# Conv3's bias on eight cores: copied into PSUM by ScalarE from group 5 on, instead of added by TensorE

## The chip, the cores and the metric

The kernel runs on all 8 cores of one Trainium2 chip, each with a share of the batch and no traffic between cores. The metric is the device time of the slowest core in microseconds. Runs of the kernel before: 159.82 to 160.11, median 160.01.

## What is computed

The reference, cut to what matters. `_bn(x, g, b, m, v)` is `g * (x - m) * rsqrt(v + 0.001) + b`; the grouped 3x3 convolution has 32 groups.

```python
def _L0_conv_ref(x, ...):
    identity = x
    h = conv(x, w1)                       # 1x1, 128 -> 64
    h = relu(_bn(h, g1, b1, m1, v1))
    h = conv(h, w2, feature_group_count=32)   # 3x3, 64 -> 64
    h = relu(_bn(h, g2, b2, m2, v2))
    h = conv(h, w3)                       # 1x1, 64 -> 128
    h = _bn(h, g3, b3, m3, v3)
    return relu(h + identity)

x = x + _L0_conv_ref(_ln_c(x), ...)       # layer norm over channels
t = _to_tokens(x)
t = t + _L0_ffn_ref(_ln_t(t), Wa, ba, Ws, bs)
```

x is 32 x 56 x 56 x 128 in fp32. `_L0_ffn_ref` decodes nibbles of each token, runs two small three-layer networks of 40 units, and adds one-hot digits to the token. The part that the change touches is the last batch norm: its scale is folded into conv3's weights, its shift (`b3 - m3 * scale`) is a vector of 128 output channels that is added to every token.

## The kernel before

Each core has 4 images, two pairs of two. A pair is cut into RING = 7 groups of 8 rows, so there are GROUPS = 14 groups of 896 tokens, 7 tiles (NJ) of 128 tokens by 128 channels. A group passes these stages, each one step of a loop over STEPS = 26 later than the one before, so that up to a dozen groups are in flight:

- statistics on VectorE (`stats1`, `moments`, `inverse`, with the root on ScalarE, `roots`), the scales on GpSimd (`scales`), the normalised tiles z on GpSimd (`normalise`, 4 tiles) and ScalarE (`normalise_act`, 3 tiles in two parts: two tiles, then one)
- `transpose` of z on TensorE, copied to SBUF by ScalarE (`zt_out`); `conv1`, its result to the ring `win` by ScalarE (`win_out`, two halves), rows copied by DMA (`copy_rows`, SyncE)
- `conv2`, three shifts; its result to `h2_sb` by ScalarE (`h2_out`)
- `conv3` into the PSUM tensor p3 (two banks); `residual` on VectorE adds p3 to z, then relu and x
- statistics of the result, `features` (VectorE), and the networks: `features`, `layer0`, `layer1`, `layer2`, `outputs` on TensorE, each followed by a copy on ScalarE (`ft_out`, `h0_out`, `h1_out`, `yt_out`); `base_pool` on GpSimd, `post` on VectorE, and the store.

Every engine has its own loop over the steps, with the order of the stages in a step written out by hand; `at(step - 5, GROUPS, conv3)` puts conv3 of group g in step g + 5. Engines wait for each other by semaphores with counts (`x1_steps` counts the two parts of `residual`: 2g - 1 means that the add of group g - 1 has read p3). An engine's queue is in order: what waits holds up all behind it.

In conv3 the tokens lie in two row halves (o = 0 and 1): partitions 0 to 63 of h2_sb hold one half of the group's tokens, 64 to 127 the other. Line 456 writes the bias with two matmuls, one for each bank of p3, that start the accumulation: a matrix of ones against `bias3`, whose 64 rows hold the shift split into three bf16 parts, broadcast along the tiles. They use the row halves of the array, 512 and 384 columns. Line 465 then adds the products, 6 matmuls of 64 rows by 128 and 2 of 64 by 64 columns of weights, which in fp32 are two passes each, so two records. `bias3` is made in the setup: `fold_conv3` (VectorE, step 4) prepares `diag` and `shift3`, `spread_conv3` (TensorE, step 3) spreads them over the partitions, `split_conv3` (VectorE, step 6) copies them out of p3.

```python
for o, lo, hi in ((0, 0, 512), (1, 512, NT)):
    rows = slice(CM * o, CM * o + CM)
    nc.tensor.matmul(p3[:, lo:hi]..., ones_bf[rows], bias3[rows, None, :].to_broadcast(...), start=True, stop=True, ...)
pe.wait_ge(h2_ready, g + 1)
```

## Time and profile before

| | |
|---|---|
| median of 3 runs | 160.01 us |
| the profiled execution's own time | 160.56 us |
| its span (slowest core, 6) | 158.7 us |
| spans of the 8 cores | 157.0 to 158.7 us |
| TensorE busy | 144.3 us, 91% |
| VectorE busy | 133.2 us, 84% |
| GpSimd busy | 116.0 us, 73% |
| ScalarE busy | 102.0 us, 64% |
| mean granted TensorE clock, core 6 | 0.988 |

The span runs from the first to the last instruction of the core; 1.9 us of the execution lie around it. PE is TensorE, DVE VectorE, ACT ScalarE, POOL GpSimd. Steps 9 to 14 are the full ones, 9.0 us each on core 6, from 51.6 to 105.6 us; steps 16 to 18 have conv2, conv3 and the networks, but no new groups on TensorE, 7.8 us each, from 113.7 to 137.2. Then follow the last groups' networks and stores.

### The profile page before, as it was taken

To read this page: it belongs to the slowest core of one execution; us is meant where nothing else is said; L and a number is where in the kernel's file an instruction comes from. 1 tells how busy PE (TensorE), PEld (TensorE's weight loads), DVE (VectorE), ACT (ScalarE), POOL (GpSimd) and SP (SyncE) were. 2 spreads that over 40 slices of the span, in tenths; PEclk is the share of its full clock that TensorE was granted. 3 is DMA by queue.
4 is the path that set the end of the run, shared out by engine and by line. 5 is a ranking of instruction groups with operands and counts; after the bars stand their busy time and mean duration, and the time that the engine had idled before them with its cause. 6 is when DMAs were issued, how large, how long until landed. Compare 5 with 4: busy or idle time off the path is not lost.

```text
span 158.7 us, 4016 instructions; the slowest of 8 cores (157.0 to 158.7 us)
## 1 busy us (share of the span) xinstructions
PE 144.3 (91%) x1281; PEld 89.2 (56%) x1281; DVE 133.2 (84%) x505; ACT 102.0 (64%) x214; POOL 116.0 (73%) x287
## 2 busy tenths in 40 slices
PE   7968979998689999999999999999999999987950
PEld 3424433455257584857667584857565656765720
DVE  0479787799999998998979998896989797799981
ACT  3038993658667788787878788787744444565720
POOL 8558742443824999898988999898969999985600
PEclk9999999999999999999999999999999999999995
DMA  4767636243270230626042710234021400004284
GB/s 134 142 191 228 166 123 179 61 116 77 103 174 4 49 120 5 167 116 165 14 81 100 269 26 0 63 156 134 4 52 57 178 0 4 0 4 202 89 345 175
DMA packets 6724, 16.95 MB, mean 107 GB/s; under 512 B 944, under 2 KB 2992, under 8 KB 6704
## 3 DMA queue, kind: packets, MB, share of 16 engines
q1 hardware_dynamic: 6560, 16.56, 34.9%
q8 instruction: 10, 0.16, 0.4%
q10 hardware_dynamic: 144, 0.15, 0.3%
q14 instruction: 10, 0.08, 0.2%
HBM read 7.13 MB, written 6.42 MB: 85 GB/s over the span
## 4 chain that ended last, share of the span: by engine, by line
PE 75%; DVE 6%; DMA 5%; ACT 5%; POOL 4%; issue 3%; SPq 1%; POOLq 0%; DVEq 0%; ACTq 0%
PE p L441 17%; PE pm L518 12%; PE p L465 9%; PE p L518 9%; PE p L416 7%; PE pt L397 6%; PE ph L505 5%; PE p L550 4%; DMA xo_sb<-x_dram 3%; POOL z_sb L907 3%; PE p L456 2%; DMA win<-win 2%; ACT zt_sb L675 1%; PE ph L482 1%; ACT win L689 1%
## 5 line engine op out<-in xcount | busy, mean ns | idle before, releaser
L893 POOL TENSOR_SCALAR xo_sb<-xo_sb,rs_sb 128x128 f32<-128x128 f32 x98 | 50.8, 531 | 0.2
L441 PE MATMUL p<-win,late_sb 128*32 128x448 f32 x336 | 34.3, 539 | 1.7 <-issue 1.3
L907 POOL TENSOR_SCALAR z_sb<-xo_sb,rs_sb 128x128 f32<-128x128 f32 x60 | 33.7, 572 | 2.7 <-POOL rs_sb L881 2.7
L877 POOL TENSOR_SCALAR rs_sb<-stats 128x14 f32<-128x14 f32 x19 | 5.0, 263 | 27.5 <-DVE rs_sb L1082 27.4
L732 ACT ACTIVATE h_sb<-ph 123x512 f32<-123x512 f32 (+1 forms) x38 | 19.8, 522 | 7.9 <-PE ph L505 7.6
L441 PEld LDWEIGHTS p<-win,late_sb 128*32 128x32 f32 x336 | 10.8, 109 | 20.9 <-issue 20.5
L689 ACT ACTIVATE win<-p,bn_bias,bn_scale 64x448 f32<-64x448 f32 x28 | 20.1, 719 | 2.9 <-PE p L416 2.4
L518 PE MATMUL pm<-h_sb,late_sb 123*126 123x256 f32 (+1 forms) x108 | 21.3, 336 | 0.0
L1026 DVE BATCH_NORM_STATS2 stats<-xo_sb 128x6 f32<-128x256 f32 x42 | 16.9, 417 | 5.2 <-DMA xo_sb<-x_dram 5.2
L712 ACT ACTIVATE z_sb<-xo_sb,rs_sb 128x128 f32<-128x128 f32 x38 | 17.2, 489 | 5.6 <-POOL rs_sb L881 5.3
L518 PEld LDWEIGHTS pm<-h_sb,late_sb 123*126 123x126 f32 x108 | 17.0, 188 | 3.6 <-issue 2.2
L1090 DVE TENSOR_TENSOR z_sb<-p,z_sb 128x896 f32<-128x896 f32 x14 | 15.2, 1084 | 3.8 <-PE p L465 3.7
L465 PE MATMUL p<-w_sb,h_sb 64*128 64x128 f32 (+1 forms) x224 | 17.4, 277 | 0.0
L699 ACT ACTIVATE h_sb<-p,bn_bias,bn_scale 128x448 f32<-128x448 f32 x14 | 10.1, 724 | 10.1 <-PE p L441 10.1
L1034 DVE BATCH_NORM_STATS2 stats<-xo_sb 128x6 f32<-128x256 f32 x42 | 16.1, 417 | 0.1
L1095 DVE SCALAR_TENSOR_TENSOR xo_sb<-z_sb,xo_sb 128x896 f32<-128x896 f32 x14 | 15.5, 1109 | 0.3
L518 PE MATMUL p<-h_sb,late_sb 123*126 123x256 f32 x56 | 15.0, 390 | 0.9 <-ACT yt_sb L752 0.9
L465 PEld LDWEIGHTS p<-w_sb,h_sb 64*128 64x128 f32 (+1 forms) x224 | 14.7, 174 | 1.7
L397 PE MATMUL pt<-early_sb,z_sb 128*128 128x128 f32 x98 | 13.7, 280 | 1.9 <-POOL z_sb L907 1.9
L416 PE MATMUL p<-zt_sb,early_sb 128*32 128x448 f32 x112 | 13.4, 551 | 1.7 <-ACT zt_sb L675 1.4
L505 PE MATMUL ph<-ft_sb,l_sb 96*123 96x256 bf16 (+1 forms) x76 | 13.8, 263 | 0.8 <-ACT h_sb L732 0.7
L397 PEld LDWEIGHTS pt<-early_sb,z_sb 128*128 128x128 f32 x98 | 10.5, 141 | 6.5 <-issue 4.3
(109 smaller groups left out, 250.8 us busy)
## 6 DMA issues: line engine op xcount, KB each, us to landing
out_dram<-xo_sb SPq DMA_DIRECT2D x14, 448.0 KB, 2.6
xo_sb<-x_dram SPq DMA_DIRECT2D x13, 448.0 KB, 4.1
win<-win SPq DMA_DIRECT2D x24, 114.0 KB, 2.3
late_sb<-late_dram SPq DMA_DIRECT2D x1, 544.0 KB, 5.6
win<-win SPq DMA_DIRECT2D x4, 85.5 KB, 2.2
xo_sb<-x_dram SPq DMA_DIRECT2D x1, 256.0 KB, 3.6
xo_sb<-x_dram SPq DMA_DIRECT2D x1, 192.0 KB, 5.3
early_sb<-early_dram ACTq DMA_DIRECT2D x1, 145.0 KB, 3.8
```

The source lines that it names most:

```text
L397: last = nc.tensor.transpose(pt[:, P * j:P * j + P], z_sb[:, v, j], ident)
L416: last = nc.tensor.matmul(p1[32 * b:32 * b + 32, 0:NH].rearrange("p (j a) -> p j a", j=NJ), w1_sb[:, HALF * h:HALF * h + HALF], zt_sb[:, v ...
L441: last = nc.tensor.matmul(p2[32 * b:32 * b + 32, 0:NH].rearrange("p (k a) -> p k a", k=NK), v2_sb[:, h, dx + 1, HALF * o:HALF * o + HALF], ...
L465: last = nc.tensor.matmul(p3[lo - P * j:hi - P * j, P * j:P * j + P], h2_sb[rows, lo - NH * o:hi - NH * o], w3_sb[rows], start=False, stop ...
L505: last = nc.tensor.matmul(layer0_bank(g, c)[0:UNITS * U0, n * p:n * p + n], l0_sb[:, c, p], ft_sb[:, g % 2, lo:lo + n], start=True, stop=True)
L518: last = nc.tensor.matmul(layer1_rows(g, c), l1_sb[:, p], h0_sb[:, c, n * p:n * p + n], start=(p == 0), stop=(p == 1))
L689: nc.scalar.activation(dst, p1[block, 0:NH].rearrange("p (a k) -> p k a", k=NK), ACT.Relu, scale=bn_scale[block, BN_SCALE1 + h:BN_SCALE1 + ...
L712: last = nc.scalar.activation(z_sb[:, v, j], x_sb[:, v, j], ACT.Identity, scale=rs_sb[:, v, 0, j:j + 1], bias=rs_sb[:, v, 1, j:j + 1])
L732: nc.scalar.activation(h0_sb[:, c, 0:n], layer0_bank(g, c)[0:UNITS * U0, 0:n], ACT.Relu).then_inc(h0_ready, 1)
L893: last = nc.gpsimd.tensor_scalar(o_sb[:, v, j], o_sb[:, v, j], rs_sb[:, w, 2, NJ + j:NJ + j + 1], rs_sb[:, w, 1, NJ + j:NJ + j + 1], ALU.m ...
L907: last = nc.gpsimd.tensor_scalar(z_sb[:, v, j], x_sb[:, v, j], rs_sb[:, v, 0, j:j + 1], rs_sb[:, v, 1, j:j + 1], ALU.mult, ALU.add)
L1026: nc.vector.bn_stats(stats[:, v, 2 * i:2 * i + 2].rearrange("p t s -> p (t s)"), x_sb[:, v, 2 * i:2 * i + 2].rearrange("p t c -> p c t"))
```

## The change

From group 5 on (`BIAS_COPIED`), ScalarE copies a wide fp32 bias, `bias3_wide`, 128 partitions by 128 channels, broadcast over the 7 tiles, into all 896 columns of p3 (`bias_out`), ahead of `h2_out` in its queue, once the add of the group before has read p3. Conv3 waits for this copy (`bias3_ready`) and issues its products alone, which add to it. Groups 0 to 4 keep the bias matmuls. The third z tile of ScalarE moves: for groups 8 and later it is written with the other two, a step's end earlier, instead of behind `win_out`, where `bias_out` now stands. The setup makes the wide bias: `diag_shift` on VectorE, one more fp32 matmul, and one more copy out of p3.

```diff
--- before.py
+++ after.py
@@ -148,6 +148,8 @@
         shift3 = sb("shift3", [P, NO, CM], BF16)
         shift3_rest = sb("shift3_rest", [P, 1])
         bias3 = sb("bias3", [P, C], BF16)
+        diag_shift = sb("diag_shift", [P, C])
+        bias3_wide = sb("bias3_wide", [P, C])
         w3_sb = sb("w3_sb", [P, C])
         l0_part = sb("l0_part", [FB, 3, 2 * 2 * U0], BF16)
         l0_rest = sb("l0_rest", [FB, 2 * 2 * U0])
@@ -234,6 +236,7 @@
         c2_psum = sem("c2_psum")
         h2_ready = sem("h2_ready")
         c3_psum = sem("c3_psum")
+        bias3_ready = sem("bias3_ready")
         x1_steps = sem("x1_steps")
         feat_steps = sem("feat_steps")
         open_steps = sem("open_steps")
@@ -252,8 +255,9 @@
         post_steps = [sem(f"post_steps{n}") for n in range(2)]
 
 
-        BN3_DIAG = 7
-        CONV3_SETUP = BN3_DIAG + 2
+        BN3_DIAG = 8
+        CONV3_SETUP = BN3_DIAG + 3
+        BIAS_COPIED = 5
         N_SETUP = CONV3_SETUP + 8 + UNITS + 2
         N_BN = 5
         N_CLEARED = 8
@@ -379,6 +383,7 @@
 
                     pe.wait_ge(setup_steps, BN3_DIAG)
                     nc.tensor.matmul(p3[:, 0:C], ones[:], diag[:], start=True, stop=True)
+                    nc.tensor.matmul(p3[:, C:2 * C], ones[:], diag_shift[:], start=True, stop=True)
                     nc.tensor.matmul(p3[:, 512:512 + C], shift3[:].rearrange("p o n -> p (o n)"), ident_bf[:], start=True, stop=True).then_inc(bn3_psum, 1)
 
                 def transpose(g):
@@ -449,9 +454,11 @@
 
                     if g == 0:
                         pe.wait_ge(setup_steps, CONV3_SETUP)
-                    if g >= 1:
+                    if g >= BIAS_COPIED:
+                        pe.wait_ge(bias3_ready, g - BIAS_COPIED + 1)
+                    elif g >= 1:
                         pe.wait_ge(x1_steps, 2 * g - 1)
-                    for o, lo, hi in ((0, 0, 512), (1, 512, NT)):
+                    for o, lo, hi in ((0, 0, 512), (1, 512, NT)) if g < BIAS_COPIED else ():
                         rows = slice(CM * o, CM * o + CM)
                         nc.tensor.matmul(p3[:, lo:hi].rearrange("p (j c) -> p j c", c=C), ones_bf[rows],
                                          bias3[rows, None, :].to_broadcast([CM, (hi - lo) // C, C]), start=True, stop=True, skip_group_check=True)
@@ -701,6 +708,13 @@
                                          scale=bn_scale[:, BN_SCALE2:BN_SCALE2 + 1],
                                          bias=bn_bias[:, BN_SCALE2:BN_SCALE2 + 1]).then_inc(h2_ready, 1)
 
+                def bias_out(g):
+
+                    if g < BIAS_COPIED:
+                        return
+                    act.wait_ge(x1_steps, 2 * g - 1)
+                    nc.scalar.copy(p3[:, 0:NT].rearrange("p (j c) -> p j c", c=C), bias3_wide[:, None, :].to_broadcast([P, NJ, C])).then_inc(bias3_ready, 1)
+
                 def normalise_act(g, part):
 
                     v = g % RING
@@ -768,11 +782,13 @@
                         at(step - 2, GROUPS, zt_out)
                         if step == FILLED - 1:
                             at(step - 1, GROUPS + BEHIND, roots)
+                        at(step - 5, GROUPS, bias_out)
                         at(step - 5, GROUPS, h2_out)
                     elif step == FIRST_FEATURES:
                         at(step - 3, GROUPS, win_out, 0)
                         at(step - 3, GROUPS, win_out, 1)
                         at(step - 2, GROUPS, normalise_act, 1)
+                        at(step - 5, GROUPS, bias_out)
                         at(step - 5, GROUPS, h2_out)
                         at(step - 8, GROUPS, ft_out)
                         at(step - 2, GROUPS, zt_out)
@@ -789,7 +805,9 @@
                         at(step - 8, GROUPS, ft_out)
                         at(step - 3, GROUPS, win_out, 0)
                         at(step - 3, GROUPS, win_out, 1)
-                        at(step - 2, GROUPS, normalise_act, 1)
+                        if step <= FIRST_FEATURES + 1:
+                            at(step - 2, GROUPS, normalise_act, 1)
+                        at(step - 5, GROUPS, bias_out)
                         at(step - 5, GROUPS, h2_out)
                         at(step - 1, GROUPS + BEHIND, roots)
                         at(step - 9, GROUPS, yt_out)
@@ -799,12 +817,15 @@
                         at(step - 8, GROUPS, h1_out, 0)
                         at(step - 8, GROUPS, h0_out, 2)
                         at(step - 1, GROUPS, normalise_act, 0)
+                        if step > FIRST_FEATURES:
+                            at(step - 1, GROUPS, normalise_act, 1)
                         if step < LAST_ROWS - 1:
                             at(step - 8, GROUPS, h1_out, 1)
                     elif step < LAST_CONV:
                         at(step - 8, GROUPS, ft_out)
                         at(step - 3, GROUPS, win_out, 0)
                         at(step - 3, GROUPS, win_out, 1)
+                        at(step - 5, GROUPS, bias_out)
                         at(step - 5, GROUPS, h2_out)
                         at(step - 1, GROUPS + BEHIND, roots)
                         at(step - 9, GROUPS, h1_out, 1)
@@ -976,6 +997,7 @@
                     nc.vector.tensor_copy(shift3[:, :, 1], shift3_rest[:].to_broadcast([P, NO])).then_inc(setup_steps, 1)
                     dve.wait_ge(setup_steps, 6)
                     nc.vector.tensor_tensor(shift3[:, :, 2], shift3_rest[:].to_broadcast([P, NO]), shift3[:, :, 1], ALU.subtract).then_inc(setup_steps, 1)
+                    nc.vector.tensor_scalar(diag_shift[:], ident, shift, None, ALU.mult).then_inc(setup_steps, 1)
 
                 def split_conv3(_):
 
@@ -983,6 +1005,7 @@
                     dve.wait_ge(bn3_psum, 1)
                     nc.vector.tensor_tensor(w3_sb[:], w3_raw, p3[:, 0:C], ALU.mult).then_inc(setup_steps, 1)
                     nc.vector.tensor_copy(bias3[:], p3[:, 512:512 + C]).then_inc(setup_steps, 1)
+                    nc.vector.tensor_copy(bias3_wide[:], p3[:, C:2 * C]).then_inc(setup_steps, 1)
 
                 def split_layer0(_):
```

TensorE's order around conv3, in a full step, before (L550 is `layer2`, L397 `transpose`, L505 `layer0`, L456 the bias matmuls, L465 conv3's products):

```order
L550 MATMUL p1<-h1_sb,late_sb 32x128 x5
L397 MATMUL pt<-early_sb,z_sb 128x128 x7
L505 MATMUL ph0<-ft_sb,l0_sb 123x256 x2
L456 MATMUL p3<-bias3,ones_bf 128x512
L456 MATMUL p3<-bias3,ones_bf 128x384
L465 MATMUL p3<-w3_sb,h2_sb 128x128 x6
L465 MATMUL p3<-w3_sb,h2_sb 64x128 x2
L505 MATMUL ph0<-ft_sb,l0_sb 123x256 x2
```

and the same place after, for groups 5 and later (the lines are 7 further down in the changed file):

```order
L557 MATMUL p1<-h1_sb,late_sb 32x128 x5
L402 MATMUL pt<-early_sb,z_sb 128x128 x7
L512 MATMUL ph0<-ft_sb,l0_sb 123x256 x2
L472 MATMUL p3<-w3_sb,h2_sb 128x128 x6
L472 MATMUL p3<-w3_sb,h2_sb 64x128 x2
L512 MATMUL ph0<-ft_sb,l0_sb 123x256 x2
```

The two bias matmuls are gone; conv3's products follow those of `layer0`. ScalarE's order from the end of one full step into the next, before (L712 `normalise_act`, L744 `h1_out`, L723 `ft_out`, L689 `win_out`, L699 `h2_out`, L758 `roots`, L752 `yt_out`, L732 `h0_out`, L675 `zt_out`):

```order
L712 ACTIVATE z_sb<-xo_sb,rs_sb 128x128 x2
L744 ACTIVATE h1_sb<-pm 126x384
L723 COPY ft_sb<-ph0 96x384
L689 ACTIVATE win<-p1,bn_bias,bn_scale 64x4x112 x2
L712 ACTIVATE z_sb<-xo_sb,rs_sb 128x128
L699 ACTIVATE h2_sb<-p2,bn_bias,bn_scale 128x448
L758 ACTIVATE std<-veps 128x14
L752 COPY yt_sb<-p1 96x128
L732 ACTIVATE h0_sb<-ph0 123x512
L675 COPY zt_sb<-pt 128x896
L732 ACTIVATE h0_sb<-ph0 123x512
```

and after:

```order
L726 ACTIVATE z_sb<-xo_sb,rs_sb 128x128 x3
L758 ACTIVATE h1_sb<-pm 126x384
L737 COPY ft_sb<-ph0 96x384
L696 ACTIVATE win<-p1,bn_bias,bn_scale 64x4x112 x2
L716 COPY p3<-bias3_wide 128x896
L706 ACTIVATE h2_sb<-p2,bn_bias,bn_scale 128x448
L772 ACTIVATE std<-veps 128x14
L766 COPY yt_sb<-p1 96x128
L746 ACTIVATE h0_sb<-ph0 123x512
L682 COPY zt_sb<-pt 128x896
L746 ACTIVATE h0_sb<-ph0 123x512
```

The bias copy has the place of the third z tile, between `win_out` and `h2_out`; that tile stands with the other two.

## Rows read from the trace of the kernel before

**Rows 1.** The page, part 1: busy us (share of the span) xinstructions.

```profile
PE 144.3 (91%) x1281; PEld 89.2 (56%) x1281; DVE 133.2 (84%) x505; ACT 102.0 (64%) x214; POOL 116.0 (73%) x287
```

**Rows 2.** Windows: us, sum; busy of PE, PEld, DVE, ACT, POOL; clock; DMA share, GB/s.

```profile
69.59:78.60 9.01, 9.01 (x94) 6.01 (x89) 8.17 (x30) 7.17 (x15) 7.92 (x22) 1.00 0.40 124
87.60:96.61 9.01, 9.01 (x94) 6.01 (x89) 8.60 (x31) 7.17 (x15) 8.55 (x23) 1.00 0.36 130
129.27:137.16 7.89, 7.89 (x76) 5.00 (x76) 5.84 (x26) 3.69 (x11) 7.67 (x20) 1.00 0.01 2
```

**Rows 3.** The chain that ended last, around one conv3: start us, us, what.

```profile
73.19 0.22 PE ph L505 x2
73.41 0.27 PE p L456
73.67 1.08 PE p L465 x16
```

**Rows 4.** TensorE's timeline around that conv3: start us, us, instruction, xcount.

```profile
73.14 0.27 PE L505 MATMUL ph<-ft_sb,l_sb 96*123 96x256 bf16 x1
73.34 0.39 PE L456 MATMUL p<-bias,ones_bf 64*128 64x512 bf16 x2
73.52 1.24 PE L465 MATMUL p<-w_sb,h_sb 64*128 64x128 f32 x16
...
74.12 0.53 PE L465 MATMUL p<-w_sb,h_sb 64*128 64x128 f32 x3
74.32 0.44 PE L465 MATMUL p<-w_sb,h_sb 64*64 64x128 f32 x4
74.48 0.28 PE L465 MATMUL p<-w_sb,h_sb 64*64 64x128 f32 x2
74.69 0.32 PE L505 MATMUL ph<-ft_sb,l_sb 96*123 96x256 bf16 x1
```

**Rows 5.** TensorE's timeline, the first two transposes behind `layer2`.

```profile
54.19 0.33 PE L397 MATMUL pt<-early_sb,z_sb 128*128 128x128 f32 x1
54.36 0.38 PE L397 MATMUL pt<-early_sb,z_sb 128*128 128x128 f32 x2
```

**Rows 6.** ScalarE's timeline in a full step; in brackets the idle time before.

```profile
69.66 1.47 ACT L689 ACTIVATE win<-p,bn_bias,bn_scale 64x448 f32<-64x448 f32 x2 [0.24 <-PE p L416]
71.16 0.49 ACT L712 ACTIVATE z_sb<-xo_sb,rs_sb 128x128 f32<-128x128 f32 x1
71.92 0.72 ACT L699 ACTIVATE h_sb<-p,bn_bias,bn_scale 128x448 f32<-128x448 f32 x1 [0.27 <-PE p L441]
...
73.44 0.60 ACT L732 ACTIVATE h_sb<-ph 123x512 f32<-123x512 f32 x1 [0.55 <-PE ph L505]
73.94 0.90 ACT L675 COPY zt_sb<-pt 128x896 f32<-128x896 f32 x1
...
76.57 0.87 ACT L712 ACTIVATE z_sb<-xo_sb,rs_sb 128x128 f32<-128x128 f32 x2
...
78.67 1.47 ACT L689 ACTIVATE win<-p,bn_bias,bn_scale 64x448 f32<-64x448 f32 x2 [0.24 <-PE p L416]
```

**Rows 7.** VectorE's timeline: an add of p3, and the root's taker a step later.

```profile
92.82 1.09 DVE L1090 TENSOR_TENSOR z_sb<-p,z_sb 128x896 f32<-128x896 f32 x1 [0.20 <-PE p L465]
...
99.79 0.24 DVE L1070 RECIPROCAL inv<-std 128x14 f32<-128x14 f32 x1 [1.18 <-ACT std L758]
```

**Rows 8.** GpSimd's timeline: the first scale of a group.

```profile
83.75 0.52 POOL L877 TENSOR_SCALAR rs_sb<-stats 128x14 f32<-128x14 f32 x1 [0.94 <-DVE rs_sb L1082]
```

**Rows 9.** Timeline of the setup, VectorE and TensorE.

```profile
13.26 0.33 DVE L968 TENSOR_SCALAR diag<-early_sb,bn_scale 128x128 f32<-128x128 f32 x1
...
16.86 0.96 PE L416 MATMUL p<-zt_sb,early_sb 128*32 128x448 f32 x8 [0.23 <-ACT zt_sb L675]
...
21.02 0.43 DVE L1026 BATCH_NORM_STATS2 stats<-xo_sb 128x6 f32<-128x256 f32 x1 [0.37 <-DMA xo_sb<-x_dram]
```

**Rows 10.** VectorE's timeline behind the last conv3.

```profile
136.91 0.20 DVE L1163 TENSOR_SCALAR yclip<-pt 128x42 f32<-128x42 f32 x1 [1.03 <-PE pt L564]
```

## The prediction

> **What bounds the kernel now.** I read the page first, for the engines' shares: TensorE is busy for 91% of the span [rows 1]. A share is a mean over stages, so the windows come next. In the steps in which all stages of the pipeline run, TensorE is busy for 9.01 of 9.01 us at the full clock of 1.00, ScalarE for 7.17, VectorE for 8.2 to 8.6, GpSimd for 7.9 to 8.6; in one of the last convolution steps TensorE is busy for 7.89 of 7.89 and ScalarE for 3.69 only [rows 2]. The third view is the chain that ended last. It runs through TensorE alone in these steps, and conv3 of one group is two pieces of it, behind two layer-0 matmuls: 0.27 us for the bias matmuls of line 456 and 1.08 for the products of line 465 [rows 3]. So whatever shortens TensorE's round is time of the kernel, as long as no other engine's round is longer than what is left.
>
> Fourteen groups pass conv3, one in each step from step 5 on. The change touches groups 5 to 13, nine of them; the conv3 of rows 3 is that of group 6. All nine stand in stretches of the kind in rows 2, the last three in the shorter one.
>
> **What leaves TensorE.** The chain's piece gives 9 x 0.27 = 2.4 us. But a piece of that chain is the time between two modelled ends, so I took the single instructions apart [rows 4]. The last layer-0 matmul before conv3 starts at 73.14 and the first bias matmul at 73.34: 0.20 us, though two layer-0 matmuls are 0.22 in the chain [rows 3], 0.11 each. The same 0.20 stands wherever conv3 changes the shape of its tiles: from the 64x128 products (the last starts at 74.12) to the 64x64 ones (74.32), and from the last of these to the next layer-0 matmul (the last pair starts at 74.48, it at 74.69). It belongs to the change of shape, not to the bias: with the bias gone, line 465 follows layer 0 directly, with 64 rows after 96, and the 0.20 stays.
>
> What goes is what lies behind it. Before: first bias matmul 73.34, first product 73.52, last 64x128 product 74.12, which is 0.78. After: the products start at 73.34. The two row halves run side by side, six passes each, 0.11 apart (73.52 to 74.07 in five intervals). The nearest row for a first pass with no matmul ahead to hide its weights is the transpose after a change of shape: 54.19 for the first, 54.36 for the second, 0.16 to 0.17 in place of 0.11 [rows 5]. So 0.16 + 4 x 0.11 = 0.60 from the first product to the last, and the halves, which now start 0.05 apart because one bias matmul has 384 columns and the other 512, start together. The saving is 0.78 - 0.60 = **0.18 us for each group**, 9 x 0.18 = **1.6 us**. Bounds: if the halves stay 0.05 apart, 0.13 (1.2 us in all); if the change of shape costs nothing once the bias is gone, the chain's 0.27 (2.4 us). I take 0.18, since three gaps of 0.20 in one conv3 speak for the gap.
>
> The Trainium skill has a rule for either side of this. "TensorEngine Tiling (Array Packing)", Key Properties, says that changing the tiling mode drains the TensorE; by it the gap stays, and the sum is 1.6. "TensorE: Matmul & The Clock Gate", The mechanism (of packing), says that a weight load is pulled ahead of matmuls in flight where the row groups don't conflict or the background buffer is its target; by it the products' weights would be there early and the sum would be 2.4. The trace has the products' loads pulled ahead only behind the bias matmuls, which have their shape.
>
> **What comes to ScalarE.** A copy of 128x896 fp32 into PSUM is not in the trace. The nearest row is its copy of 128x896 out of PSUM, 0.90 us [rows 6]; the bounds are 0.72, what 448 strided elements take there (h2_sb), and twice the nearest, 1.8, should a source that is repeated seven times or a write into PSUM go at half the rate. I take 0.90. The third z tile of groups 8 to 13 moves from behind the win copies to the two others, which costs 0.38 there (two take 0.87, one 0.49) and frees 0.49. ScalarE's round becomes 7.17 + 0.90 - 0.11 = 7.96 of 8.83.
>
> It must also lie right in the queue. The copy stands where the z tile stood: 71.16, after the win copies. It ends at 72.06; h2_out, queued behind it, starts then instead of at 71.92, and ends at 72.78. TensorE wants h2_sb at 73.34, so 0.56 is left [rows 6]. The copy's own wait, for the residual add of the group before, costs nothing: the add that starts at 92.82 and takes 1.09 [rows 7] is waited for by the copy some 27.0 behind the 71.16, at 98.2. The root behind h2_out comes 0.1 later, and the layer-0 copy, which waits until 73.44 for TensorE, has 0.3 left. The third z tile stands before two copies and the next win copies, where ScalarE had a wait of 0.24, and the round is 0.18 shorter: the win copies begin up to 0.38 - 0.24 + 0.18 = 0.32 late. Nothing on TensorE asks for them in that step, but they delay what is queued behind, so that of the 0.56 at least 0.24 is left.
>
> **The others.** VectorE gets its root 0.1 late and conv3 0.18 early. Of two successive steps it spends 0.20 waiting for conv3 and 1.18 for the root in one, so in the pair some 1.4 are free [rows 7], and the round shortens by 0.36 for the pair. GpSimd waits 0.94 ahead of one of its scales [rows 8]; over the two full windows of rows 2 its busy time is 7.92 + 8.55 = 16.5, VectorE's 16.8, of 17.7 that the shorter rounds give. Neither becomes the bound, but both come close enough to be a rival. In the last convolution steps ScalarE idles for over half. Behind them VectorE waits 1.03 us at 136.9 for TensorE's output transpose [rows 10], so the long tail starts as much earlier as TensorE does, and its own work is not touched.
>
> **The setup.** TensorE gets one more 128x128 fp32 matmul, two passes of 0.11; it is covered by the 0.23 for which TensorE waits for zt_sb at 16.86. VectorE gets a scaling of 128x128, whose like took 0.33, and a copy that I put at the same; the second lies ahead of a wait of 0.37 for a load of x at 21.02 [rows 9]. Where a cover fails that is 0.2 to 0.3. I take zero.
>
> **Sum.** 160.56, the profiled execution's own time, minus 1.6 is 158.95. It stands 0.55 above the median of the runs, so the median becomes 160.01 - 1.6 = **158.4**.
>
> **The rivals.**
> Full gain: the change of shape is hidden, 0.27 for each group, 157.6. For it: the chain's piece. Against: the three gaps. 0.12.
> Another round takes over in part: GpSimd or VectorE, whose windows of 8.55 and 8.60 in one step of each pair are near the new 8.83, hold the six full steps, and only the last three (groups 11 to 13) give 0.18 each: 160.0 - 0.5 = 159.5. For it: these windows, and the contention that a new alignment could bring. Against: the slack of the pair. 0.11.
> Slower: the copy is long and h2_out, queued behind it, comes too late for conv3. At 0.90 + 0.56 = 1.46 us TensorE begins to wait (1.14 if the win copies are late too); 0.18 more and the wait eats the gain. At 1.8, h2_out ends at 73.68 + 0.05 for the hand-over, TensorE loses 0.39 and has 0.18 of saving: 6 x 0.21 = 1.3 lost, 3 x 0.18 = 0.5 kept in the last steps, where ScalarE idles; 160.8. For it: the form of the copy is new, and the win copies lose their wait. 0.08.
> The change does not pay at all: the weights' load of line 465, without the bias to hide it, takes the 0.18 back: 160.0. For it: such a load, two row halves at once, is nowhere bare in the trace. Against: the transposes' bare load costs 0.05 [rows 5]. 0.05.
> The forecast itself: 0.64.
>
> **The range.** The forecast's own bounds are 1.2 to 1.8 us of gain less up to 0.3 for the setup: 158.2 to 159.1. Down to the full gain and up to the part gain it is **157.5 to 159.4**; outside lie the last two rivals and the rim of the others. A measurement tells 0.2%, 0.3 us, from no change. Faster 0.87, same 0.05, slower 0.08.
>
> **What would show it.** In the profile after: nine conv3 without bias rows, the first product 0.20 after the last layer-0 matmul, the next layer-0 matmul 1.37 after that one instead of 1.55; rounds of 8.83 with TensorE busy throughout; a copy of 0.9 on ScalarE and no wait of TensorE for h2_sb; the tail from the last conv3 on as long as before. The prediction is wrong if the first product starts much less or much more than 0.20 after layer 0, if the copy takes over 1.1 and TensorE waits for h2_sb, or if waits for VectorE, GpSimd or ScalarE show on TensorE in the full steps.

## The result and the profile after

The changed kernel takes **159.44 us** (median of 5 runs, 159.19 to 159.55) against 160.01 (5 runs as well), a ratio of 0.9958 (95% interval 0.9940 to 0.9975). It is faster, by 0.4% or 0.6 us; 1.6 us were predicted, and the time lies just above the predicted range. Its profiled execution has the following shares (the page, part 1: busy us, share of the span, instructions).

```profile
PE 143.9 (91%) x1265; PEld 88.3 (56%) x1265; DVE 134.2 (85%) x507; ACT 108.7 (69%) x223; POOL 117.3 (74%) x287
```

TensorE has 0.4 us less work than in [rows 1], ScalarE 6.7 more for nine more instructions, the copies. The windows of one full step and of a late one (us, sum; busy of PE, PEld, DVE, ACT, POOL; clock; DMA share, GB/s):

```profile
72.97:81.86 8.89, 8.89 (x89) 5.89 (x88) 8.14 (x30) 7.86 (x16) 7.81 (x21) 1.00 0.32 80
119.90:127.70 7.80, 7.80 (x76) 4.83 (x75) 7.06 (x25) 4.50 (x10) 7.80 (x14) 1.00 0.30 120
```

TensorE is still busy throughout, but a round is 8.89 instead of the 9.01 of [rows 2]: 0.12 less, where 0.18 was expected. The late step is the middle one of the three last convolution steps; [rows 2] shows the last. In the kernel before the middle one was

```profile
121.39:129.27 7.88, 7.88 (x79) 4.91 (x82) 6.68 (x27) 3.68 (x11) 7.88 (x17) 1.00 0.30 119
```

so GpSimd is busy throughout that step in both kernels, 7.88 of 7.88 and 7.80 of 7.80.

The two ends of the gain can be read apart. I split each trace at single instructions: from the first product of group 4 to the last product of group 13 (TensorE's nine rounds), and from there to the last VectorE instruction (the tail). Medians over the eight cores; the cores agree within 0.02 us in the rounds and within some 0.1 in the tail, 0.2 at most in the kernels of the experiments:

| | nine rounds | tail | of it, first yclip to the end of the last features |
|---|---|---|---|
| before | 78.96 | 21.15 | 10.21 |
| after | 77.89 | 21.55 | 10.61 |

So TensorE's rounds give 1.07 us, which is 9 x 0.12, and the tail takes 0.40 of it back; 0.67 is left, and the medians differ by 0.57. The prediction missed in both parts, for different reasons.

**The rounds.** TensorE around the conv3 of the same group as in [rows 4], first as a piece of the chain of waits:

```profile
73.04 1.23 PE p L472 x16
```

The pieces of 0.27 and 1.08 in [rows 3] have become one of 1.23. The single instructions, from TensorE's timeline:

```profile
72.77 0.27 PE L512 MATMUL ph<-ft_sb,l_sb 96*123 96x256 bf16 x1
72.97 0.38 PE L472 MATMUL p<-w_sb,h_sb 64*128 64x128 f32 x2
73.18 0.50 PE L472 MATMUL p<-w_sb,h_sb 64*128 64x128 f32 x6
...
73.84 0.44 PE L472 MATMUL p<-w_sb,h_sb 64*64 64x128 f32 x4
74.20 0.43 PE L512 MATMUL ph<-ft_sb,l_sb 96*123 96x256 bf16 x2
```

And the first weight load of the products, from the timeline of the loads:

```profile
72.97 0.19 PEld L472 LDWEIGHTS p<-w_sb,h_sb 64*128 64x128 f32 x2 [0.17 <-issue]
```

The first products start 0.20 behind the last layer-0 matmul, both halves together (x2 at 72.97), and their load no earlier than they do. The change to the 64x64 tiles costs its 0.20 as before. But the second pass starts at 73.18, 0.21 behind the first, not 0.16. From layer-0 matmul to layer-0 matmul it is 74.20 - 72.77 = 1.43 instead of 1.37.

What such a pass has to load stands in the groups of TensorE's weight loads, here of the changed kernel in one step (mean ns of one behind the busy time):

```profile
L402 PEld LDWEIGHTS pt<-early_sb,z_sb 128*128 128x128 f32 x7 | 0.7, 140 | 0.2 <-issue 0.2
L472 PEld LDWEIGHTS p<-w_sb,h_sb 64*128 64x128 f32 x12 | 0.7, 187 | 0.2 <-issue 0.2
...
L472 PEld LDWEIGHTS p<-w_sb,h_sb 64*64 64x64 f32 x4 | 0.2, 131 | 0.1
```

A load for the products takes 187 ns, one for the transposes 140: 47 ns more, and 0.21 - 0.16 is 0.05 of the miss of 0.06. The same view of the kernel before gives 189 and 141 for them, so this could have been read beforehand.

**ScalarE** around that conv3:

```profile
70.79 0.91 ACT L716 COPY p<-bias_wide 128x896 f32<-128x896 f32 x1
71.72 0.73 ACT L706 ACTIVATE h_sb<-p,bn_bias,bn_scale 128x448 f32<-128x448 f32 x1
```

The copy takes 0.91 (0.90 predicted), h2_out ends at 72.45, and TensorE wants it at 72.97: a slack of 0.52 where 0.56 was worked out [rows 6].

**The tail.** VectorE behind the last conv3, with the 1.03 of [rows 10] still ahead of it:

```profile
135.58 0.20 DVE L1186 TENSOR_SCALAR yclip<-pt 128x42 f32<-128x42 f32 x1 [1.03 <-PE pt L571]
135.70 0.26 DVE L1139 TENSOR_TENSOR tvar<-veps,rs_sb 128x7 f32<-128x7 f32 x1
135.88 0.26 DVE L1140 SCALAR_TENSOR_TENSOR cen<-stats,xo_sb 128x14 f32<-128x14 f32 x1
...
136.32 0.71 DVE L1148 SCALAR_TENSOR_TENSOR flags<-xo_sb,thr 128x448 bf16<-128x448 f32 x1
...
138.46 1.18 DVE L1118 SCALAR_TENSOR_TENSOR xo_sb<-z_sb,xo_sb 128x896 f32<-128x896 f32 x1
...
141.87 0.95 DVE L1225 SCALAR_TENSOR_TENSOR xo_sb<-hot,xo_sb 128x224 f32<-128x224 f32 x2
...
143.63 0.17 DVE L1139 TENSOR_TENSOR tvar<-veps,rs_sb 128x7 f32<-128x7 f32 x1
...
146.04 0.15 DVE L1180 TENSOR_SCALAR feat<-picks 128x14 bf16<-128x14 f32 x1
```

The same `tvar` takes 0.26 at 135.70 and 0.17 at 143.63. The same instructions in the kernel before, where yclip starts at 136.91:

```profile
137.03 0.24 DVE L1116 TENSOR_TENSOR tvar<-veps,rs_sb 128x7 f32<-128x7 f32 x1
137.19 0.16 DVE L1117 SCALAR_TENSOR_TENSOR cen<-stats,xo_sb 128x14 f32<-128x14 f32 x1
...
137.50 0.62 DVE L1125 SCALAR_TENSOR_TENSOR flags<-xo_sb,thr 128x448 bf16<-128x448 f32 x1
...
142.96 0.82 DVE L1202 SCALAR_TENSOR_TENSOR xo_sb<-hot,xo_sb 128x224 f32<-128x224 f32 x2
```

These four were shorter by 0.02, 0.10, 0.09 and 0.13 there, which is 0.34 of the 0.40; the add took 1.18 in both. At the end of this stretch TensorE waits for VectorE, so the stretch is the path:

```profile
146.25 0.37 PE L489 MATMUL pt<-ident_bf,feat 128*96 128x128 bf16 x3 [0.24 <-DVE feat L1180]
```

GpSimd at that time (L914 are the base tiles, x14 two groups of them, L898 the scales):

```profile
117.46 0.52 POOL L898 TENSOR_SCALAR rs_sb<-stats 128x14 f32<-128x14 f32 x1 [1.63 <-DVE rs_sb L1105]
...
119.72 8.43 POOL L914 TENSOR_SCALAR xo_sb<-xo_sb,rs_sb 128x128 f32<-128x128 f32 x14
128.13 0.21 POOL L898 TENSOR_SCALAR rs_sb<-stats 128x14 f32<-128x14 f32 x1
...
129.92 6.64 POOL L914 TENSOR_SCALAR xo_sb<-xo_sb,rs_sb 128x128 f32<-128x128 f32 x14
136.53 0.57 POOL L898 TENSOR_SCALAR rs_sb<-stats 128x14 f32<-128x14 f32 x1
...
137.76 4.40 POOL L914 TENSOR_SCALAR xo_sb<-xo_sb,rs_sb 128x128 f32<-128x128 f32 x7
```

In the kernel before, where L877 and L893 are the same lines:

```profile
118.26 0.52 POOL L877 TENSOR_SCALAR rs_sb<-stats 128x14 f32<-128x14 f32 x1 [1.53 <-DVE rs_sb L1082]
...
120.52 7.49 POOL L893 TENSOR_SCALAR xo_sb<-xo_sb,rs_sb 128x128 f32<-128x128 f32 x14
...
130.58 6.66 POOL L893 TENSOR_SCALAR xo_sb<-xo_sb,rs_sb 128x128 f32<-128x128 f32 x14
...
138.31 4.03 POOL L893 TENSOR_SCALAR xo_sb<-xo_sb,rs_sb 128x128 f32<-128x128 f32 x7
```

From the first scale on GpSimd never pauses for more than 0.14 us in either kernel, until 142.2 and 142.3. But in the kernel before its 28 tiles of groups 8 to 11 ended 0.33 us behind the first yclip, and here they end 0.97 behind it (136.55 against 135.58). Measured from the first product of group 4, this stretch of GpSimd starts at 62.75 before and 62.20 after, takes 19.0 and 19.1 us, and ends at 81.75 and 81.31: 0.44 earlier, while the yclip comes 1.08 earlier (81.41 and 80.33).

### The profile page after: what moved, and what is told of

The parts are those of the page before. It is cut to its first block, busy times and chain, and to the rows that moved or that the text cites. A ratio compares the mean times of both kernels' runs of the same rounds, so it can differ in the third digit from the quotient of the medians.

```text
span 157.6 us, 4004 instructions; the slowest of 8 cores (156.4 to 157.6 us)
## 1 busy us (share of the span) xinstructions
PE 143.9 (91%) x1265; PEld 88.3 (56%) x1265; DVE 134.2 (85%) x507; ACT 108.7 (69%) x223; POOL 117.3 (74%) x287
## 4 chain that ended last, share of the span: by engine, by line
PE 69%; DVE 12%; DMA 7%; POOL 4%; ACT 3%; issue 3%; SPq 1%; POOLq 0%; DVEq 0%
PE p L446 17%; PE p L472 10%; PE pm L525 9%; PE p L525 7%; DMA xo_sb<-x_dram 7%; PE pt L402 6%; PE p L421 6%; PE ph L512 5%; PE p L557 3%; POOL z_sb L928 3%; DVE l_sb L1038 1%; DVE xo_sb L1225 1%; PE ph L489 1%; ACT win L696 1%; PE pt L571 1%
## 5 line engine op out<-in xcount | busy, mean ns | idle before, releaser
L914 POOL TENSOR_SCALAR xo_sb<-xo_sb,rs_sb 128x128 f32<-128x128 f32 x98 | 52.3, 546 | 0.2
L928 POOL TENSOR_SCALAR z_sb<-xo_sb,rs_sb 128x128 f32<-128x128 f32 x60 | 34.3, 584 | 2.7 <-POOL rs_sb L902 2.7
L898 POOL TENSOR_SCALAR rs_sb<-stats 128x14 f32<-128x14 f32 x19 | 5.4, 282 | 25.7 <-DVE rs_sb L1105 25.5
L726 ACT ACTIVATE z_sb<-xo_sb,rs_sb 128x128 f32<-128x128 f32 x38 | 16.5, 489 | 6.9 <-POOL rs_sb L902 6.7
L525 PE MATMUL pm<-h_sb,late_sb 123*126 123x256 f32 (+1 forms) x108 | 21.3, 336 | 0.0
L472 PE MATMUL p<-w_sb,h_sb 64*128 64x128 f32 (+1 forms) x224 | 18.0, 286 | 0.0
L1118 DVE SCALAR_TENSOR_TENSOR xo_sb<-z_sb,xo_sb 128x896 f32<-128x896 f32 x14 | 16.0, 1146 | 0.3
L472 PEld LDWEIGHTS p<-w_sb,h_sb 64*128 64x128 f32 (+1 forms) x224 | 13.7, 173 | 3.3 <-issue 1.6
L682 ACT COPY zt_sb<-pt 128x896 f32<-128x896 f32 x14 | 12.6, 901 | 1.8 <-PE pt L402 1.6
```

Source lines behind the costliest of these rows:

```text
L472: last = nc.tensor.matmul(p3[lo - P * j:hi - P * j, P * j:P * j + P], h2_sb[rows, lo - NH * o:hi - NH * o], w3_sb[rows], start=False, stop ...
L525: last = nc.tensor.matmul(layer1_rows(g, c), l1_sb[:, p], h0_sb[:, c, n * p:n * p + n], start=(p == 0), stop=(p == 1))
L726: last = nc.scalar.activation(z_sb[:, v, j], x_sb[:, v, j], ACT.Identity, scale=rs_sb[:, v, 0, j:j + 1], bias=rs_sb[:, v, 1, j:j + 1])
L914: last = nc.gpsimd.tensor_scalar(o_sb[:, v, j], o_sb[:, v, j], rs_sb[:, w, 2, NJ + j:NJ + j + 1], rs_sb[:, w, 1, NJ + j:NJ + j + 1], ALU.m ...
L928: last = nc.gpsimd.tensor_scalar(z_sb[:, v, j], x_sb[:, v, j], rs_sb[:, v, 0, j:j + 1], rs_sb[:, v, 1, j:j + 1], ALU.mult, ALU.add)
```

## The experiments

**Theory:** GpSimd is saturated (it works without a pause) in the last convolution steps, keeps its own time while TensorE runs ahead, and its tiles then lie beside VectorE's chain, whose instructions they lengthen. **Rivals:** ScalarE's copy or the moved z tile does it. The times below are medians beside runs of the kernel before on the same chip (160.07 to 160.26 in the timed batches), the ratio with its 95% interval; the lengths are the two of the table above. The last column is how long behind the first yclip GpSimd ends the 28 base tiles of groups 8 to 11, on cores 0 and 6; it is 0.3 in the kernel before and 1.0 in the changed one. e5 and e9 were run once each and not timed; they are read in the trace alone.

| run | ratio | time | nine rounds | tail | tiles end |
|---|---|---|---|---|---|
| e1_before_relief | 1.0006 (0.9987 to 1.0025) | 160.20 | 78.96 | 21.11 | -1.4 to -1.5 |
| e2_after_relief | 0.9926 (0.9899 to 0.9953) | 159.02 | 77.89 | 21.11 | -1.1 |
| e3_no_copy | 0.9923 (0.9893 to 0.9953) | 159.03 | 77.89 | 21.32 | 0.7 |
| e4_z_back | 0.9975 (0.9950 to 1.0000) | 159.70 | 77.96 | 21.55 | 1.0 to 1.5 |
| e5_one_half | not timed | | 77.83 | 21.61 | 1.5 |
| e6_last_three | 0.9991 (0.9964 to 1.0017) | 160.14 | 78.60 | 21.55 | 1.0 |
| e7_relief_act | 0.9907 (0.9875 to 0.9939) | 158.94 | 77.89 | 21.11 | -1.1 |
| e8_relief_act12 | 0.9926 (0.9902 to 0.9951) | 159.12 | 77.89 | 21.11 | -1.1 |
| e9_one_alone | not timed | | 77.77 | 21.58 | 1.0 to 1.5 |
| e10_first_six | 0.9973 (0.9943 to 1.0002) | 159.56 | 78.24 | 21.18 | 0.3 to 0.5 |
| e11_root_first | 0.9979 (0.9951 to 1.0006) | 159.95 | 77.89 | 21.29 | 0.5 |
| e12_root_late | 0.9946 (0.9916 to 0.9975) | 159.25 | 77.89 | 21.28 | 0.5 |

**1. Fewer tiles on GpSimd.** Six of the seven base tiles of group 9 are left out, in the kernel before (e1) and in the changed one (e2).

```
-                    for j in range(half) if part == 0 else range(half, NJ):
+                    first = (half, NJ - 1)[part] if g == 9 else (0, half)[part]
+                    for j in range(first, (half, NJ)[part]):
```

> The kernel before, with six of the seven base tiles of group 9 left out on GpSimd (they are not computed), some 3.2 us less work in the stretch in which GpSimd works without a pause (121 to 137 us). Theory 1 (GpSimd's tiles lie over VectorE's feature chain of the tail in the changed kernel, hardly before): the kernel before gains little here, 0 to 0.2 us. Theory 2 (the tail's length is VectorE's or TensorE's own, whatever GpSimd does): 0.

> The changed kernel with the same six tiles left out. Theory 1: the tail from the last conv3 to VectorE's last instruction goes from 21.55 back to 21.15 or less, and the time falls by 0.4 us or more, to 159.0 or below; against the run of before with the same tiles left out it is 1.07 us faster. Theory 2: the tail stays at 21.55 and the time at 159.4.

The tail of the changed kernel falls from 21.55 to 21.11, that of the kernel before by 0.04 only. So the tiles cost the changed kernel what they don't cost the one before, and with them gone it has its whole 1.07.

**2. Without the copy.** ScalarE copies one column instead of 896; the bias is missing in the rest.

```
-  nc.scalar.copy(p3[:, 0:NT].rearrange("p (j c) -> p j c", c=C), bias3_wide[:, None, :].to_broadcast([P, NJ, C])).then_inc(bias3_ready, 1)
+  nc.scalar.copy(p3[:, 0:1], bias3_wide[:, 0:1]).then_inc(bias3_ready, 1)
```

> The changed kernel whose bias copy has one column instead of 896, in its place and with its waits, so that groups 5 and later get no bias. Theory 1: rounds of 8.89 and a tail of 21.5 stay, 159.4, since ScalarE's copy costs nothing. Rival (the copy, which lies ahead of the root and so ahead of VectorE's inverse, puts VectorE late in the tail): the tail goes back to 21.15, 159.0.

The rounds don't change at all: on TensorE's path the copy costs nothing. The tail falls to 21.32, about half of the loss, which neither the theory (21.5) nor the rival (21.15) had expected. How ScalarE comes into the tail shows in GpSimd's timeline there:

```profile
124.86 1.31 POOL L914 TENSOR_SCALAR xo_sb<-xo_sb,rs_sb 128x128 f32<-128x128 f32 x3
126.14 1.04 POOL L898 TENSOR_SCALAR rs_sb<-stats 128x14 f32<-128x14 f32 x1
127.15 0.21 POOL L900 TENSOR_SCALAR rs_sb<-rs_sb 128x14 f32<-128x14 f32 x1
```

The scale L898 takes 1.04 here and 0.21 elsewhere, because VectorE's add of xo_sb (line 1118, 1.19 us) starts at 125.91. The kernel before has the same (a scale of 1.03 at 128.16). In the changed kernel the same kind of add is met by a base tile:

```profile
126.79 1.36 POOL L914 TENSOR_SCALAR xo_sb<-xo_sb,rs_sb 128x128 f32<-128x128 f32 x1
```

```profile
126.82 1.09 DVE L1118 SCALAR_TENSOR_TENSOR xo_sb<-z_sb,xo_sb 128x896 f32<-128x896 f32 x1
```

A tile takes 0.5 otherwise. One add costs GpSimd some 0.8 us whichever instruction it meets. The copy makes the root, behind it in ScalarE's queue, later, and with it the result that GpSimd's saturated stretch starts from. Measured from the first product of group 4, the root that this stretch needs starts at 60.54 in the changed kernel and at 60.37 without the copy, the stretch at 62.20 and 62.04, its second block of 14 tiles at 74.67 and 74.31, and that block ends at 81.31 and 81.03. (In between the difference is larger, 72.87 against 71.79 for the scale behind the first block, since the add falls into that block in the one and behind it in the other.)

**3. The z tile.** The third z tile of groups 8 to 13 goes back ahead of the copy.

```
@@ behind win_out of a full step
-                        if step <= FIRST_FEATURES + 1:
-                            at(step - 2, GROUPS, normalise_act, 1)
+                        at(step - 2, GROUPS, normalise_act, 1)
@@ behind normalise_act, 0
-                        if step > FIRST_FEATURES:
-                            at(step - 1, GROUPS, normalise_act, 1)
```

> The changed kernel with the third z tile back behind the win copies, ahead of the bias copy. Theory 1: h2_out comes 0.4 later, which the 0.56 us ahead of conv3 take up: rounds of 8.89 and 159.4. If less room is left than I worked out, TensorE waits for h2_sb in the six full steps: up to 0.1 each, 160.0.

The rounds lose 0.07 once, the tail nothing. The timed ratio, 0.9975 with an interval up to 1.0000, tells it neither from the changed kernel nor from the one before. By the trace the move is worth at most 0.07, and is no cause of the loss.

**4. What the bare first pass costs.** In e5 the first product of the second half is left out (one of the eight of a conv3, not of 28 as the expectation says), in e9 that half altogether (the same edit without the condition on n).

```
                         for o in range(NO):
+                            if g >= BIAS_COPIED and n == 0 and o == 1:
+                                continue
```

> The changed kernel with the first product of the second row half left out from group 5 on (so one of 28 products of a conv3 is not computed for half of the rows, and the output lacks it). In the changed kernel the first pass of two halves to the next takes 0.213 us and the later ones 0.11. Theory (the two halves' weights come one behind the other when nothing covers them, so both halves bare cost about 0.10 more): with one half in the first pass, the first pass to the second takes 0.11 to 0.16, and the three and six rounds are 0.05 to 0.10 per group shorter. Rival (the first pass is longer because of its longer first matmul alone, whatever the number of weight loads): it stays at 0.21. One look, so no time to 0.2 us is expected of it; the rounds are read in the trace (before 9.01, changed 8.89).

> The changed kernel with all products of the second row half left out from group 5 on, so that conv3 of groups 5 to 13 has one row half alone (the output lacks that half's part). In the changed kernel the two halves open together with four weight loads 0.108 us apart in pairs, and the first pass takes 0.213; in the 64x64 tiles two halves of 64 columns are loaded 0.055 apart, as one half of 128 columns is in the transposes, and the first pass takes 0.16. Theory (the halves' weights pass through one load path at some 0.053 us for 128 columns, and the first pass is one pass of 0.11 plus the bare loads of both halves): with one half alone the first load pair is 0.053 to 0.06 apart and the first pass takes 0.16. Rival (the first pass of 64x128 fp32 products costs 0.21 by its own shape): it stays at 0.21 with one half.

e5 could not tell: the second half then opens with its second product, as early and as bare, and the first pass takes 0.21 still. e9 can. TensorE's timeline of e9:

```profile
71.57 0.27 PE L514 MATMUL ph<-ft_sb,l_sb 96*123 96x256 bf16 x1
71.77 0.37 PE L474 MATMUL p<-w_sb,h_sb 64*128 64x128 f32 x1
...
71.98 0.38 PE L474 MATMUL p<-w_sb,h_sb 64*128 64x128 f32 x2
```

And its weight loads:

```profile
71.77 0.18 PEld L474 LDWEIGHTS p<-w_sb,h_sb 64*128 64x128 f32 x1 [0.17 <-issue]
71.88 0.19 PEld L474 LDWEIGHTS p<-w_sb,h_sb 64*128 64x128 f32 x1
```

With one half alone the first pass takes 0.21 (71.77 to 71.98) and its loads are 0.11 apart, as with two. The theory that the two halves' loads make the price together falls: it belongs to a 128-column load of this kind, alone or in pairs. Whether its 64 rows or its operand make it so, no run here tells. The Trainium skill, "TensorE: Matmul & The Clock Gate", LDWEIGHTS (loading the stationary operand), gives a load as its number of columns divided by 1.2, in ns; for 128 columns that makes 107, an estimate. The 0.11 here agrees, and the transposes that I had gone by, also 128 columns wide, do not, with 0.05 to 0.06 behind a pass of 0.11 [rows 5].

**5. Which rounds bring the loss.** The copy for groups 11 to 13 alone (e6, `BIAS_COPIED = 11`), and for groups 5 to 10 alone (e10, a second bound `BIAS_UNTIL = 11` beside the first, in conv3 and bias_out).

> Only groups 11 to 13 get the bias by ScalarE's copy (the number of the first copied group is 11 instead of 5). By the rounds, TensorE gains 3 x 0.12 = 0.36 us. Theory (the tail loses because GpSimd's tiles end late against VectorE's chain, which comes from the last groups' rounds being shorter while GpSimd is saturated, and from the copies of the last groups): most of the tail loss is there too, 0.2 to 0.4, so the time is within 0.2 of before, 159.9 to 160.2. Rival (the tail loss comes with the sum of all nine groups' gain): the tail loses 0.13 at most and the time is 0.2 to 0.3 below before.

> Only groups 5 to 10 get the bias by ScalarE's copy; groups 11 to 13 keep the bias matmuls. TensorE gains 6 x 0.12 or a little more, 0.75. Theory (the tail loses where the last three rounds are shorter, as the run with the copy in groups 11 to 13 alone had the whole 0.40 of it): the three last rounds are 23.95 as before and the tail is 21.1 to 21.2, so the time is 0.7 below before, 159.3 to 159.5 against 160.1. Rival (the tail loses by an order of GpSimd's work that any earlier gain brings about): the tail is 21.4 or more and the gain is 0.3 to 0.4.

e6 gains 0.36 in the rounds and loses all 0.40 in the tail: 160.14, nothing. e10 gains 0.72 in the rounds and its tail is 21.18. So the loss is made in the last three steps, and it is not a share of the gain. In the two lengths six groups gain 0.69 and nine 0.67. The timed runs of e10 are less clear: 159.56 against the 159.3 to 159.5 expected, and an interval that just takes in no change (1.0002).

With e3 the lateness of the tiles comes apart in two steps. In e10 GpSimd's stretch starts 0.72 earlier, as the rounds do, and its tiles end 0.34 behind the yclip as before. The three shorter rounds, in which TensorE gains 0.36 and GpSimd nothing, make that 0.69 (e3, without the copy). ScalarE's copy in these steps adds 0.28, of it 0.16 by the later root, which makes the 0.97 of the changed kernel.

**6. The root's place.** ScalarE's root ahead of h2_out in steps 6 to 18 (e11), or from step 10 on (e12).

```
                         at(step - 5, GROUPS, bias_out)
+                        at(step - 1, GROUPS + BEHIND, roots)
                         at(step - 5, GROUPS, h2_out)
-                        at(step - 1, GROUPS + BEHIND, roots)
```

> The changed kernel with ScalarE's root of a group ahead of h2_out instead of behind it (steps 6 to 18). The root's input is there 0.35 us before h2_out can start in step 17 (122.42 against 122.77), so it fits into ScalarE's idle time, and the root comes up to 0.8 us earlier. Theory (a part of the tail's 0.40 comes by the copy delaying the root, and with it GpSimd's scales and the start of its saturated stretch): GpSimd's scales of the last full step come 0.1 or more earlier and the tail falls to 21.3 or less, as without the copy, time 159.2 or less. Rival (VectorE's own queue sets when the root's result is taken, so its position on ScalarE is nothing): GpSimd's scales and the tail stay, 21.5, time 159.4; where the root's input comes late it delays h2_out and TensorE's rounds get longer.

> The changed kernel with the root ahead of h2_out from step 10 on only; steps 6 to 9 keep it behind. With the root ahead in steps 6 to 18 the tail fell from 21.55 to 21.29, but the first product of group 4 came some 1.0 us later (55.5 us behind the first instruction against 54.4 to 54.6 in the others), the loss lying between the first conv3 and that of group 3. Theory (the root ahead helps the tail through GpSimd's earlier scales, and costs in the filling steps alone, where its input comes late and holds h2_out back): the filling is as in the changed kernel, the tail 21.2 to 21.4, time 159.0 to 159.3. Rival (the tail's gain came with the later start, not with the root's place): the tail is 21.55 again.

The root starts at 59.83 instead of 60.54 in e11, GpSimd's saturated stretch 0.7 earlier in both (61.50 instead of 62.20), its 28 tiles end 0.5 earlier, and the tail falls to 21.3. That the start of GpSimd's stretch sets a part of the loss is so shown twice, by the copy and by the root. In e11 the filling of the pipeline takes it back and the time is 159.95, where 159.2 or less was expected, since there the root's input is late and TensorE waits for h_sb, as its timeline shows at group 1:

```profile
33.09 1.30 PE L472 MATMUL p<-w_sb,h_sb 64*128 64x128 f32 x16 [0.69 <-ACT h_sb L706]
```

e12 keeps the filling of the changed kernel and has the shorter tail. Its ratio, 0.9946 (0.9916 to 0.9975), is not told from the 0.9958 of the changed kernel; the gain is read in the tail alone.

**7. All the work, elsewhere.** The six tiles of group 9 are not left out but done by ScalarE (e7); e8 gives it three tiles of group 12 as well (in e8 `BASE_ACT = {9: 6, 12: 3}` and `base_act(12, 0, 3)` behind yt_out of step 19).

```
+                def base_act(g, first, n):
+                    v = g % RING
+                    w = (v + BEHIND) % RING
+                    act.wait_ge(rs_steps, N_RS * (g + BEHIND + 1))
+                    act.wait_ge(feat_steps, N_FEAT * g + F_READ)
+                    for j in range(first, first + n):
+                        nc.scalar.activation(o_sb[:, v, j], o_sb[:, v, j], ACT.Identity,
+                                             scale=rs_sb[:, w, 2, NJ + j:NJ + j + 1],
+                                             bias=rs_sb[:, w, 1, NJ + j:NJ + j + 1]).then_inc(base_act_ready, 1)
@@ steps 16 to 18
                         at(step - 5, GROUPS, bias_out)
+                        if step >= LAST_CONV - 2:
+                            base_act(9, 4 * (step - LAST_CONV + 2), 2)
...
                         at(step - 8, GROUPS, h0_out, 0)
+                        if step == LAST_CONV - 2:
+                            base_act(9, 2, 2)
@@ base_pool
+                    for j in range(min(BASE_ACT.get(g, 0), half), half) if part == 0 else range(max(BASE_ACT.get(g, 0), half), NJ):
@@ post, part 5
+                            if g in BASE_ACT:
+                                dve.wait_ge(base_act_ready, sum(n for h, n in BASE_ACT.items() if h <= g))
```

> The changed kernel with all its work done, but six of the seven base tiles of group 9 on ScalarE, in its idle time of steps 17 and 18, instead of on GpSimd. Theory (GpSimd is saturated from step 15 on and its tiles then lie over VectorE's last chain): the tail falls from 21.55 to about 21.1 as in the run that left these tiles out, rounds as in the changed kernel, time 158.9 to 159.2. Rival (ScalarE's added 2.4 us delay h2_out or the outputs between the layers): a gain in the tail is given back in the last two rounds, time 159.4 or more.

> As the kernel that moves six base tiles of group 9 to ScalarE, and three of group 12 as well, which GpSimd works on beside VectorE's chain between the last conv3 and the last features. Theory (what lengthens that chain is GpSimd's tiles beside VectorE's operations): GpSimd's block of group 12 shrinks from 4.0 to 2.2 us and the tail falls by another 0.1 to 0.3, to 20.8 to 21.0, time 158.7 to 159.0. Rival (the chain is bounded by TensorE's and ScalarE's steps there, or the ScalarE tiles delay layer 1's output): no gain or a loss over the kernel with group 9 alone.

e7 has the rounds of the changed kernel and the tail of 21.11: **158.94**, a ratio of 0.9907 (0.9875 to 0.9939). That is clearly better than the kernel before; the changed kernel has 0.9958 (0.9940 to 0.9975) from another batch, and the two intervals just do not meet. VectorE's chain in it, beside that of the changed kernel above:

```profile
135.66 0.20 DVE L1203 TENSOR_SCALAR yclip<-pt 128x42 f32<-128x42 f32 x1 [1.03 <-PE pt L573]
135.78 0.16 DVE L1156 TENSOR_TENSOR tvar<-veps,rs_sb 128x7 f32<-128x7 f32 x1
135.85 0.17 DVE L1157 SCALAR_TENSOR_TENSOR cen<-stats,xo_sb 128x14 f32<-128x14 f32 x1
...
136.17 0.62 DVE L1165 SCALAR_TENSOR_TENSOR flags<-xo_sb,thr 128x448 bf16<-128x448 f32 x1
...
138.25 1.09 DVE L1135 SCALAR_TENSOR_TENSOR xo_sb<-z_sb,xo_sb 128x896 f32<-128x896 f32 x1
...
141.58 0.82 DVE L1244 SCALAR_TENSOR_TENSOR xo_sb<-hot,xo_sb 128x224 f32<-128x224 f32 x2
```

And GpSimd:

```profile
119.79 4.85 POOL L931 TENSOR_SCALAR xo_sb<-xo_sb,rs_sb 128x128 f32<-128x128 f32 x8
125.25 0.21 POOL L915 TENSOR_SCALAR rs_sb<-stats 128x14 f32<-128x14 f32 x1 [0.61 <-DVE rs_sb L1122]
...
136.98 3.98 POOL L931 TENSOR_SCALAR xo_sb<-xo_sb,rs_sb 128x128 f32<-128x128 f32 x7 [1.92 <-DVE feat L1170]
```

From 135.05 on GpSimd is idle until 136.98, and `tvar` is back at 0.16, `cen` at 0.17, `flags` at 0.62, the add at 1.09, the pair at 0.82. These five give 0.10 + 0.09 + 0.09 + 0.09 + 0.13 = 0.50, and the stretch from yclip to the last features shortens by 0.49 (10.61 to 10.12). Not all of it is owed to the tiles of groups 8 to 11. The last pair meets group 12's block: in the changed kernel that block ends at 142.16, behind the start of the pair at 141.87, in e7 at 140.96, ahead of 141.58, and in the kernel before at 142.34, ahead of 142.96.

e8 takes another 1.2 us off GpSimd's tiles and gains nothing, where another 0.1 to 0.3 was expected: the tail stays at 21.11 to the hundredth. So what is left of the tail does not hang on these tiles.

## Why the prediction was wrong, step by step

- *What bounds the kernel:* right. TensorE is busy throughout in the rounds, and what its round lost is what the kernel gained up to the last conv3.
- *The gap of 0.20 stays at the change of shape:* right (72.77 to 72.97), and it stayed at the others as well. The Trainium skill's rule on the drain ("TensorEngine Tiling (Array Packing)", Key Properties) is borne out by these gaps. The full gain that was worked out from the Trainium skill's other rule ("TensorE: Matmul & The Clock Gate", The mechanism) did not come for this pair of shapes: the products' first load begins with its matmul, both at 72.97.
- *The halves start together:* right.
- *The first pass costs 0.16:* the step that failed first. It was sized by the transposes, another shape and another operand, whose load takes 140 ns where the products' takes 187. It costs 0.21, so a group gives 0.12 and not 0.18 (the last 0.01 is in the passes, 0.112 and not 0.11 apart): 1.07 us instead of 1.6. The figure stayed even under the lower bound of 1.2, since that bound varied the halves' start and not the load; for the upper bound of 1.8 of the range no working is given. The rival "the weights' load takes the 0.18 back" had the right mechanism, a bare load, though not for its reason of two halves at once (e9); it takes a third.
- *ScalarE's copy 0.90, h2_out with 0.56 to spare:* right (0.91 to 0.93; 0.52). The rival of a slow copy did not come.
- *The others have slack:* right for the full steps (8.89 throughout), wrong for the last three. The slack of VectorE and GpSimd was counted over a pair of full steps, and in the last convolution steps I named ScalarE's idle time alone, though [rows 2] has GpSimd at 7.67 of 7.89 there, and the step ahead of it at 7.88 of 7.88. The rival "another round takes over in part" had the right engine and the wrong way: GpSimd never makes TensorE wait in the rounds.
- *The tail starts earlier and its own work is not touched:* the step that failed second. It starts 1.07 earlier, but takes 0.40 longer, since GpSimd's work moved by 0.44 only and came to lie over VectorE's.
- *The setup costs nothing, the z tile little:* the z tile by 0.07 at most, of the right sign (e4). The setup was not tried by itself; the first product of group 4 scatters between the cores by 1.7 us before and by 1.4 after (medians 54.8 and 54.5), more than the price in question.

Together 1.6 - 0.5 (the pass, nine times 0.06) - 0.4 (the tail) = 0.7, against 0.57 measured, with 0.67 in the two profiled executions' rounds and tails.

Still open in part: which of GpSimd's tiles lengthens which of VectorE's instructions. The last column of the table goes with the medians of the tails (21.11 where the tiles end ahead of yclip, 21.15 to 21.18 at 0.3 to 0.5, 21.28 to 21.32 at 0.5 to 0.7, 21.55 to 21.61 from 1.0 on), but not with every core: in e11 one core has a tail of 21.36 with its tiles 0.44 late, another 21.22 with 0.55. The pair of line 1225 goes by group 12's block, as shown above; for the others I tried no kernel that moves a single tile.

## What to carry to other kernels

Where an edit takes away the matmul that hides a weight load, price the bare pass by the weight-load row of that very shape and operand, not by another opener's. Where the bounding engine gets faster, ask which saturated engine does not follow it: its work then slides over what comes next, and even an engine that nobody waits for costs time through what it shares with one on the path. Look at the last steps by themselves; the mean over full steps hides it. And a saturated helper beside an idle one is a cheap place for a gain once the bound has moved: leaving out the same six tiles was worth 0.04 of tail before the change and 0.44 after it.

## What the hardware showed that I had not expected

A GpSimd instruction that meets a VectorE instruction on two SBUF operands does not share with it but waits it out: 1.36 instead of 0.5 for a tile, 1.04 instead of 0.21 for a scale, beside an add of 1.09 to 1.19 us. The other way round VectorE's small instructions take 0.26 instead of 0.16; that is not a whole tile's time, and no run here shows what it is made of. The Trainium skill, "SBUF — State Buffer", SBUF: two separate sides, describes the pair of ports that the two engines share as an exclusive lock held for the whole instruction; the trace agrees for the long add. And a bare weight load for a 64x128 fp32 product takes 0.11 us with one row half or two, while the transposes of 128x128 and the layer-0 matmuls behind a change of shape pay about 0.05.
